# A token-routed language tower on one core: routed parts of five and three sequences, with some expert groups moved ahead

**Trace summary.** How to read it: one execution, slowest core, us unless ns; L and a number is a source line. 1 busy time by engine, 2 the same in 40 slices (tenths; PEclk the granted TensorE clock), 3 DMA queues, 4 the chain that set the end, 5 groups by cost and what they waited for, 6 DMA issues and landing times.

```text
span 886.8 us, 14094 instructions
## 1 busy us (share of the span) xinstructions
PE 628.9 (71%) x4094; PEld 379.2 (43%) x4094; DVE 564.2 (64%) x1545; ACT 345.8 (39%) x769; POOL 295.4 (33%) x297
## 2 busy tenths in 40 slices
PE   2669999898988999999945586424699799960000
PEld 1235363453553554635511252312688678750000
DVE  4558689889798888888889687678422212243111
ACT  1444836645556437355513421213244344430000
POOL 0100020110010100200100777600677677757774
PEclk9979999999999999999967698557699999995555
DMA  4982102002100000000000120000245456532121
GB/s 104 391 173 42 30 1 48 24 1 48 25 1 14 11 1 1 1 1 1 2 0 1 59 86 26 27 19 16 71 129 134 113 116 135 132 104 61 38 49 28
DMA packets 80891, 50.17 MB, mean 57 GB/s; under 512 B 54720, under 2 KB 73536, under 8 KB 79680
## 3 DMA queue, kind: packets, MB, share of 16 engines
q1 hardware_dynamic: 70768, 40.84, 17.3%
q0 software_dynamic: 8192, 8.40, 4.2%
q10 hardware_dynamic: 1872, 0.15, 0.2%
HBM read 17.87 MB, written 23.10 MB: 46 GB/s over the span
## 4 chain that ended last, share of the span: by engine, by line
PE 29%; DVE 15%; POOL 14%; issue 7%; ACT 3%; DMA 1%; DVEq 0%; POOLq 0%; ACTq 0%
POOL idx_all L514 7%; POOL xs_dram L502 7%; PE wide L824 6%; PE wide L724 5%; PE outp L970 4%; PE outp L755 3%; PE outp L813 2%; PE outp L867 1%; ACT xt L543 1%; PE trp L713 1%; PE trp L724 1%; PE wide L745 1%; PE trp L957 1%; DVE gst L1223 1%; DVE ht L1346 1%
## 5 line engine op out<-in xcount | busy, mean ns | idle before, releaser
L502 POOL DMA_INDIRECT xs_dram<-xn_all,x_rows x128 | 128.2, 1002 | 146.6 <-DVEq L1385 108.2
L492 POOL TENSOR_TENSOR stat<-stat,neg_half 128x8 f32<-128x8 f32 x24 | 39.3, 1637 | 361.4 <-DVEq L1091 361.4
L1431 DVE TENSOR_TENSOR ering<-outp,idx_all 128x64 f32<-128x64 f32 x256 | 40.3, 218 | 125.5 <-PE outp L970 99.0
L824 PE MATMUL wide<-ffn_wd,ht 128*128 128x512 f32 x256 | 118.9, 603 | 0.9 <-DVEq L1196 0.9
L681 ACT ACTIVATE ht<-wide,moe_b 128x128 f32<-128x128 f32 x256 | 73.0, 368 | 114.2 <-PE wide L724 113.2
L543 ACT ACTIVATE xt<-trp 128x512 f16<-128x512 f16 (+1 forms) x56 | 34.1, 654 | 155.8 <-PE trp L713 155.8
L724 PE MATMUL wide<-ering,moe_w 128*128 128x128 f16 x768 | 83.6, 232 | 0.2
L970 PE MATMUL outp<-moe_w,ht 128*128 x512 | 71.7, 285 | 9.3 <-DVEq L1421 8.5
L724 PEld LDWEIGHTS wide<-ering,moe_w 128*128 x768 | 66.6, 101 | 20.6 <-issue 2.3
L713 PE MATMUL trp<-ident,xs 128*128 128x128 f16 x384 | 31.3, 232 | 57.9 <-DVEq L1120 40.7
L514 POOL DMA_INDIRECT idx_all<-ys_dram,y_rows x64 | 63.0, 984 | 25.9 <-issue 19.2
(11 more groups left out here) (217 smaller groups left out, 1146.2 us busy)
## 6 DMA issues: line engine op xcount, KB each, us to landing
xs_dram<-xn_all SPq DMA_DIRECT2D x8, 1024.0 KB, 10.8
ys_dram<-ering SPq DMA_DIRECT2D x64, 128.0 KB
idx_all<-idx_dram SPq DMA_DIRECT2D x8, 512.0 KB, 4.9
h_all<-in_L_ffn_W SPq DMA_DIRECT2D x8, 256.0 KB, 4.4
w_stage<-in_L_ffn_W SPq DMA_DIRECT2D x8, 256.0 KB, 5.5
xs_dram<-xn_all,x_rows POOLq DMA_INDIRECT x128, 2.1
idx_all<-in_L_ffn_b SPq DMA_DIRECT2D x1, 2048.0 KB, 9.2
out<-h_all SPq DMA_DIRECT2D x8, 256.0 KB, 2.6
```

The lines of the kernel that those rows point to most:

```text
L502: pool.indirect_dma_start(out=xs_dram[half][:, :], out_offset=bass.IndirectOffsetOnAxis(ap=x_rows[half][:, k, t:t + 1], axis=0), in_=xn_al ...
L824: last = pe.matmul(wide[t % 4][:, :], ht[:, parity(q), c, t * P:(t + 1) * P], ffn_wd[:, c, :, :].rearrange("p d e -> p (d e)"), start=(c = ...
```

**Timings so far.**

| | before |
|---|---|
| median of three runs | 892.53 us |
| the profiled execution, its own time | 888.69 us |
| its span in the profile | 886.8 us |
| TensorE matmul busy | 628.9 us (71%) |
| VectorE busy | 564.2 us (64%) |
| ScalarE busy | 345.8 us (39%) |
| GpSimd busy | 295.4 us (33%) |
| mean granted TensorE clock | 0.871 of full speed |

**Task.**

```python
h = tanh(concat(emb1[x // 128], emb2[x % 128]) @ W.T + b)      # 8 x 1024 x 64
h = h + attention(layernorm(h))          # softmax(h h' / 8) h, within a sequence
h = h + experts8(layernorm(h))           # hidden 256, gelu, the best of 8 experts
h = h + state_space(layernorm(h))        # silu, convolution of 5 taps, silu, scan, product
x = layernorm(h)
logits = x @ Wr + br                     # 64 experts
topk_logits, topk_idx = top_k(logits, 2)
gates = softmax(topk_logits)
for e in range(64):                      # only the two chosen ones count for a token
    y = relu(x @ W1[e] + b1[e]) @ W2[e] + b2[e]
    out = out + combine[:, e:e + 1] * y  # combine holds the gates
h = h + out
```

**Patch.** The parts are now sequences 0 to 4 and 5 to 7: 144 and 112 blocks, 36 and 28 groups, 80 and 48 scatters, 80 and 48 gathers. `route(0)` stands between units 5 and 6, and the top experts of sequence 4 are taken at the end of unit 5. Of the first part's scatters 14 and 5 are issued between the reciprocal roots that GpSimd computes for unit 6, the rest behind them. Fourteen of the first part's 36 groups are taken out of the loops and put at five places (`AHEAD`): 3 behind `ssm_in` of unit 8, 4 behind its `ssm_out`, 3 behind its router, 1 in `route(1)`, 3 behind that. For 12 of them the bias is added by a TensorE product with a row of ones, and ScalarE, not VectorE, moves the result out of PSUM. In `route(1)` the counts and places use other PSUM banks. In all units the first expert product stands ahead of the gate logits. Below is the core of the diff; buffers that were laid out anew are left out.

```diff
-TH = SEQS * T // HALVES
+CHUNK = (5, 3)
+FIRST = (0, 5)
+TILES = SEQS * T
+TC = tuple(n * T for n in CHUNK)
+T0 = tuple(n * T for n in FIRST)
...
-BLOCKS = TH * P * TOP // P + EX
+BLOCKS = tuple(n * TOP + EX for n in TC)
 GROUP = 4
-GROUPS = BLOCKS // GROUP
+GROUPS = tuple(n // GROUP for n in BLOCKS)
+G0 = (0, GROUPS[0])
...
+        def cnt_bank(half, k):
+            return (trp + outp + trp)[k] if half == 0 else (trp + outp[1:])[k]
+
+        def place_bank(half, k):
+            return (wide + trp[1:])[k] if half == 0 else (trp + outp[1:])[k]
+
+        def expert_bank(half):
+            return outp[0] if half == 0 else trp[0]
+
+        AHEAD = (3, 4, 3, 1, 3)
+        N_AHEAD = sum(AHEAD)
+        EARLY_ROWS = (14, 5)
+
+        def ahead(stage):
+            return range(sum(AHEAD[:stage]), sum(AHEAD[:stage + 1]))
...
+            def scatter(half, start, end):
+                for n in range(start, end):
+                    t, k = n // TOP, n % TOP
+                    pool.indirect_dma_start(
+                        out=xs_dram[half][:, :],
+                        out_offset=bass.IndirectOffsetOnAxis(ap=x_rows[half][:, k, t:t + 1], axis=0),
+                        in_=xn_all[:, T0[half] + t, :], in_offset=None).then_inc(scattered[half], 16)
+
             for n in range(len(ROOT_UNITS)):
                 for k, st in enumerate((stat, stat, stat, stat0)):
                     pool.wait_ge(var_ready, len(LN) * n + k + 1)
                     pool.tensor_tensor(st[:, 2, :], st[:, 1, :], neg_half[:, :], ALU.pow).then_inc(root_ready, 1)
-
-
+                    if n == len(ROOT_UNITS) - 1 and k < len(EARLY_ROWS):
+                        if k == 0:
+                            pool.wait_ge(rows_ready, 1)
+                            pool.wait_ge(xn_saved, CHUNK[0])
+                            pool.wait_ge(zero_stored, 16 * ZEROS)
+                        scatter(0, sum(EARLY_ROWS[:k]), sum(EARLY_ROWS[:k + 1]))
+
+            scatter(0, sum(EARLY_ROWS), TOP * TC[0])
+            pool.wait_ge(rows_ready, 3)
+            pool.wait_ge(xn_saved, SEQS)
+            scatter(1, 0, TOP * TC[1])
...
+            def experts_ahead(stage):
+
+                for n in ahead(stage):
+                    hidden(0, Batch(None, n))
+                    if n >= 2:
+                        g = Batch(None, n - 2)
+                        act.wait_ge(yb_mm, g + 1)
+                        act.wait_ge(yb_stored[g.place()], g.landed(0))
+                        act.activation(yb[:, g.place(), :, :].rearrange("p j d -> p (j d)"), outp[0][:, 0:GROUP * D],
+                                       ACT.Copy).then_inc(yb_ready, 1)
...
+                if not front:
+                    act.wait_ge(expert_ready, 1)
+                    experts_ahead(0)
...
                     context_sums(q, 1)
                 if back:
                     silu2(prev)
+                if not front:
+                    experts_ahead(1)
...
                     evacuate(prev, 3)
                     save_rows(prev)
+                if not front:
+                    experts_ahead(2)
...
+            chosen = {}
+
+            def experts_ahead(stage):
+
+                if stage == 0:
+                    pe.wait_ge(expert_ready, 1)
+                    pe.wait_ge(moe_loaded, 16)
+                    pe.wait_ge(b2_loaded, 16)
+                    pe.wait_ge(w1_cast, PARTS * (EX // STAGE_E))
+                    pe.wait_ge(ones_ready, 1)
+                    pe.wait_ge(d_done, SEQS * T)
+                for n in ahead(stage):
+                    g = Batch(None, n)
+                    chosen[n] = experts(pe, 0, g)
+                    up_projection(0, g, chosen[n], wide[g.place()])
+                    if n >= 2:
+                        pe.wait_ge(hb_ready, n - 1)
+                        pe.wait_ge(yb_ready, n)
+                        for j, e in enumerate(chosen[n - 2]):
+                            dst = outp[0][:, j * D:(j + 1) * D]
+                            pe.matmul(dst, hbt[(n - 2) % RING][:, j * P:(j + 1) * P],
+                                      moe_w2[:, bass.ds(e, 1), :].rearrange("p a n -> p (a n)"), start=True, stop=False)
+                            last = pe.matmul(dst, ones_row, moe_b2[0:1, bass.ds(e, 1), :].rearrange("p a n -> p (a n)"),
+                                             start=False, stop=True)
+                        last.then_inc(yb_mm, 1)
+
...
                     transposes(prev, 2)
                     ssm_in(prev)
+                    experts_ahead(0)
                 if back:
                     ssm_out(prev, front, pre)
                 elif pre:
                     embedding(q.after())
+                if not front:
+                    experts_ahead(1)
                 if front:
                     hidden_layer(q, back, pre)
                 if front:
+                    pe.wait_ge(gelu_done, q.count(4, 2))
+                    expert_layer(q, range(1))
                     gate_logits(q, range(HALF))
-                    expert_layer(q, range(1))
+                    expert_layer(q, range(1, 2))
                     gate_logits(q, range(HALF, T))
-                    expert_layer(q, range(1, 2))
...
                     router(prev)
+                if not front:
+                    experts_ahead(2)
...
+                for k in range(CHUNK[half]):
+                    if k == 4:
+                        pe.wait_ge(cnt_ready, FIRST[half] + 1)
                     for first in range(TOP):
-                        last = pe.matmul((trp + outp)[k][:, :], ones[:, :],
-                                         pick[first][:, 8 * k:8 * (k + 1), :].rearrange("p t e -> p (t e)"),
+                        last = pe.matmul(cnt_bank(half, k)[:, :], ones[:, :],
+                                         pick[half][first][:, T * k:T * (k + 1), :].rearrange("p t e -> p (t e)"),
                                          start=(first == 0), stop=(first == TOP - 1))
                     last.then_inc(cnt_mm, 1)
-                for k in range(4):
+                for k in range(CHUNK[half]):
+                    if k == 4:
+                        pe.wait_ge(cnt_ready, FIRST[half] + 2)
+                    elif half:
+                        pe.wait_ge(cnt_ready, FIRST[half] + k + 1)
                     for first in range(TOP):
-                        last = pe.matmul(wide[k][:, :], before[:, :],
-                                         pick[first][:, 8 * k:8 * (k + 1), :].rearrange("p t e -> p (t e)"),
+                        last = pe.matmul(place_bank(half, k)[:, :], before[:, :],
+                                         pick[half][first][:, T * k:T * (k + 1), :].rearrange("p t e -> p (t e)"),
                                          start=(first == 0), stop=(first == TOP - 1))
                     last.then_inc(place_mm, 1)
+                if half:
+                    experts_ahead(3)
                 pe.wait_ge(eb_ready, half + 1)
-                pe.matmul(outp[0][0:1, 0:BLOCKS], eb[:, :], ident[:, 0:BLOCKS], start=True, stop=True).then_inc(expert_mm, 1)
+                if half:
+                    pe.wait_ge(place_taken, 1)
+                for k in range(0, BLOCKS[half], P):
+                    n = min(P, BLOCKS[half] - k)
+                    last = pe.matmul(expert_bank(half)[0:1, k:k + n], eb[:, k // P:k // P + 1], ident[:, 0:n], start=True, stop=True)
+                last.then_inc(expert_mm, 1)
 
...
-            for n in range(1, LAST):
+            for n in range(1, CHUNK[0] + 1):
                 unit(Group(None, n))
-            xt_there(Group(None, LAST), 0)
+            xt_there(Group(None, CHUNK[0] + 1), 0)
             route(0)
             pe.wait_ge(expert_ready, 1)
+            for n in range(CHUNK[0] + 1, LAST):
+                unit(Group(None, n))
             unit(Group(None, LAST), pre=False)
             unit(Group(None, SEQS), front=False, pre=False)
             route(1)
 
+            experts_ahead(4)
...
-                    layernorm(2, prev, (lambda: top_values(prev.before()) if prev.n else None) if pool_roots else None)
-                if back and 0 < prev.n != LAST - 1:
+                    layernorm(2, prev, (lambda: top_values(prev.before()) if prev.n not in (0, CHUNK[0]) else None) if pool_roots else None)
+                if back and prev.n not in (0, CHUNK[0]):
...
-                if back and prev.n in (LAST - 2, LAST):
+                if back and prev.n in (CHUNK[0] - 1, LAST):
...
+                if BLOCKS[half] > P:
+                    step(dve.tensor_scalar(nb[:, 4, :], nb[:, 2, :], float(P), iota_p[:, 0:1], ALU.subtract, ALU.is_le))
+                    step(dve.tensor_reduce(eb[:, 1:2], nb[:, 4, :], AX, ALU.add))
...
+                    if half and k == 0:
+                        dve.sem_inc(place_taken, 1)
...
-            for n in range(1, LAST):
+            for n in range(1, CHUNK[0] + 1):
                 unit(Group(None, n))
             route(0)
```

(105 more changed lines are left out.)

185 lines of the change are left out of this document (87 added, 98 removed).

**Outcome.** Run time went up by 0.71%.

The changed kernel takes 896.82 us (median of 13 runs, 895.25 to 898.25), the kernel before 890.50 us (median of 13 runs, the three named above among them). The ratio is 1.0071, with a 95% interval of 1.0054 to 1.0088: slower by 0.7%, where 870 us had been forecast.

What follows compares the result with a forecast made beforehand. GpSimd was taken to bound the tail and VectorE the part ahead; 16 scatters fewer (20 us) and a wait gone (6) made 26 us less, against some 4 us of delay, part given back: 870 us, range 857 to 885.

Steps and rivals of the forecast that it cites:

- The tail bound by GpSimd: From the second half's first scatter to the end: GpSimd works almost without pause, 236 us in place of 262.
- The first part's 22 remaining groups are stored about when the scatters end: TensorE behind the second routing: 22 groups at 2.5 us each, 56 us, against 48 scatters of 60.7 us.
- The routings cost together what they did: Both routings: the first grows by a quarter of its large VectorE operations (2.3 us and more each), the second shrinks alike.
- a group there costs 3 to 5 us by the clock; they delay the remainder by some 4 us; the busier TensorE gives part back: Last remainder: seven groups in TensorE's order, where it idled 8.6 and 8.3 us, delay it by some 4 us.
- The way to the other side that it named: Up to the routing's end: eleven groups at 1.2 GHz, ScalarE's hand-overs bare, 66 us against 30 idle, about 903 us.
- the class within 1%: Whole kernel: time within 1% of the kernel before, chance 0.11; faster by over 1% had 0.85, slower 0.04.

**Why the prediction was wrong.**

The main cause of the 0.7% loss is the price of the expert groups that the change runs early. Each of twelve adds its bias by products with one row of ones, by turns with the down projections on all 128 rows. Such a group took 6.56 us of TensorE in the last remainder at a granted clock of 0.50, against 2.5 us for a group in the loops. With only these bias products put on all 128 rows (identity times bias) a group took 2.9 to 3.6 us where 2.4 GHz was granted, as for eight of the twelve, and 5.1 us at 1.2 GHz, and the kernel took 867.8 us in place of 896.8: from 0.7% slower to 2.5% faster (ratio 0.9745, interval 0.9697 to 0.9792). That is the 870 us of the forecast, so the idea of the change was sound and the price of its groups was not.

- **The tail bound by GpSimd: right in its sizes.** The prediction said that 48 scatters and 128 gathers in place of 64 and 128, and the wait of 6.7 us before the last gathers gone, take the tail, from the first scatter of the second part to the end, from 262 to 236 us. Measured was 243.3, 7 us more, and 6.6 of them are one term: the wait before the first gather was 10.0 us, not 3.4. With the bias on all rows that wait was 3.7 us and the tail 867.2 - 630.7 = 236.5 us.
- **"The first part's 22 remaining groups are stored about when the scatters end": wrong, by a cost put ahead of them.** Their own pace was nearly right: 2.6 us each, 2.5 forecast. But TensorE only came to them at 659 us, 8.6 us behind the first scatter, since it was still at the dear groups.
- **"The routings cost together what they did": right.** The first cost 5.4 us more, the second 5.5 less. With the split alone, no group run early, the first scatter of the second part was at 624.7 us, before at 624.9, and the kernel took 888.96 us, no different from the kernel before.
- **The step that failed: "a group there costs 3 to 5 us by the clock; they delay the remainder by some 4 us; the busier TensorE gives part back".** Three things in it failed. First, it took the bias products of a group to cost at most its down projections, so 5 us at most. Each change between a product on a part of the rows and a full one cost some 0.18 us at 1.2 GHz (0.62 us from start to start, 0.43 without the change), and a group took 6.56 us; with the bias on all rows it was in the range, 2.9 to 5.1 us. Second, the 4 us of delay hold only at the cheap end: seven groups at 3 us are 21, against 16.9 us of idle time. At its own 5 us the delay is 18 us, and the clock that was to rise with the work stood at 0.50 over 26 us without a recorded pause; measured were 17.8. Third, only seven groups were in the sum. The three behind the router were put at nothing; they cost 8.0 us beyond the hole of 9 us there. The three under the convolution cost nothing, as forecast. So the groups delayed the remainder by 25.8 us in place of some 4, and the second routing's scatters came 25.5 us later.
- **The way to the other side that it named is the one taken, in part.** It said that all eleven groups up to the routing's end at 1.2 GHz, 6 us each, would make 903 us, and gave 0.04 to a time more than 1% slower. Six of the eleven ran at 1.2 GHz, at up to 6.56 us each, and the kernel took 896.8 us, 0.7% slower, which lies in the class within 1% with its chance of 0.11. ScalarE, which it named too, did not hold TensorE up: between 582 and 628 us its rows have no idle time but one of 0.26 us.
- **What sets the end of the changed kernel.** Neither the later routing nor its scatters do. With three of the dear groups moved from before the router to behind the routing, the scatters came 18 us earlier and the kernel took 896.76 us, as before the move. TensorE's list up to the last group of the first part set the first gather, at 720.8 and 722.3 us. Cheaper groups helped: the bias products left out gave 861.0 us, with the first gather then bound by the scatters. No groups in the remainder at all helped less, 889.0 us, for then they came behind it and the first gather waited 29 us for them.

The Trainium skill, page "TensorEngine Tiling (Array Packing)", section "Key Properties", says that a change of the tiling mode drains TensorE. That a product on 1 or 64 rows between products on 128 is such a change is a reading of this document, and that the lost time is a drain no row shows. The traces fit both: 0.62 us in place of 0.43 with 64 rows as with one, and 1.1 us less a group when six of eight changes were taken out. The sum had no term for it.

Why the clock stayed low isn't settled. With turns of part and full products it was 0.57 on average over 582 to 660 us, with one row and with 64; with the four one-row products together 0.66 (0.50 first, 0.81 behind); with full products only 0.88; with none 0.92. So these kernels had a lower clock with products on a part of the rows, and the lowest with them by turns. But the full rows do not by themselves keep it up: with them TensorE also ran at 0.50 from 619.6 to 631 us, nearly without idle time, behind a wait of 2.8 us. And one-row products standing together did not pull it down: it stayed at 1.00 from 612 to 622 us through two such groups. Whether it is the time lost at each change, which no row shows as idle, or the unused rows, these runs don't tell apart.

**What to carry to other kernels.**

Work put into an engine's idle time must be priced as it will run there: at that stretch's clock, with all its added instructions, and against the length of the hole (here four groups of 6.56 us against a hole of 8.3 us, and three of 4.6 to 6.6 us against one of 9). To add a bias by a product next to full ones, use all rows (an identity and the bias on all partitions) or don't break up the row of full products. When two chains meet at one wait, here scatters and expert stores, shortening the one that does not end the wait changes no time; look which of them ends it.

**What the runs showed of the hardware.**

- **A matmul on fewer rows is dearer than a full one when it stands between full ones.** fp32, 64 columns, two records each: 0.62 us from start to start at 1.2 GHz and 0.36 at 2.4, against 0.43 and 0.22 with all rows. One and 64 rows are alike. Standing together, four one-row products took 1.90 us with one change, and four full ones 1.76. The records of such products overlap (0.69 us long, 0.62 apart), so the profile shows the engine as busy throughout.
- **A TensorE with no idle row can stay at 1.2 GHz.** Here for 26 us, 582 to 608 (busy 26.0 of 26.0 us, clock 0.50). In the same trace it rose to 1.00 behind the state space input and the first up projections, at 570 us, and was back at 0.50 at 578, behind one group with such products by turns, a wait of 1.6 us and fp32 products on all rows. With the bias on all rows it ran at 0.50 for 11.4 us (busy 11.2) behind a wait of 2.8 us. The Trainium skill, page "TensorE: Matmul & The Clock Gate", section "Why this matters for your kernels", advises to keep TensorE busy without pauses to hold the full clock; here that was not enough, and the measurement decides.
- **The clock depends on the products, not on their placement alone:** the same groups at the same places, with the bias on all rows, had a clock of 0.90 over 582 to 608 us, in place of 0.50.
